# Clearing whole column tiles of 128 partitions ahead of the first moments, with weight rows of zero under them

**Profile.** One profiled execution on the slowest core, in us unless ns is written; L12 is line 12 of the kernel. 1 busy time (PEld: TensorE's weight loads), 2 busy tenths in 40 slices (PEclk: granted clock), 3 DMA queues, 4 the chain that ended last, 5 costly groups with the idle time before them and its releaser, 6 DMA issues.

```text
span 171.5 us, 3168 instructions
## 1 busy us (share of the span) xinstructions
PE 158.3 (92%) x1124; PEld 119.6 (70%) x1129; DVE 140.6 (82%) x250; ACT 103.7 (60%) x186; POOL 48.8 (28%) x62
## 2 busy tenths in 40 slices
PE   0899999999999999799988999999999999999992
PEld 0736676557989656679964676786887878887861
DVE  3886688599996699998787985999888895999972
ACT  2122138343054357257696979796897689989641
POOL 7589995000000089600515012012415000000000
PEclk9999999999996999999999999999999999999999
DMA  5999000000000000000000009500000003841102
GB/s 148 368 306 399 13 4 0 0 6 4 0 0 0 0 4 2 0 0 0 4 0 2 2 10 272 216 0 0 2 4 0 0 0 105 257 137 31 31 0 61
DMA packets 5233, 10.23 MB, mean 60 GB/s; under 512 B 627, under 2 KB 2287, under 8 KB 4962
## 3 DMA queue, kind: packets, MB, share of 16 engines
q1 hardware_dynamic: 4902, 9.74, 17.2%
q10 hardware_dynamic: 316, 0.29, 0.6%
HBM read 9.47 MB, written 0.56 MB: 58 GB/s over the span
## 4 chain that ended last, share of the span: by engine, by line
PE 71%; DVE 15%; issue 4%; ACT 2%; POOL 2%; DMA 2%; POOLq 1%; DVEq 0%; ACTq 0%
PE ps L1530 63%; PE ps L1817 2%; DVE room L1173 2%; DMA x_sb<-in_x 2%; PE ps L1597 2%; POOL rstd L582 1%; DVE room L1180 1%; DVE sq L1225 1%; DVE st L1076 1%; POOL rstd L580 1%; POOLq L94 1%; DVE room L1358 1%; ACT sq L783 1%; DVE xcT L1210 1%; DVE room L1070 1%
## 5 line engine op out<-in xcount | busy, mean ns | idle before, releaser
L886 ACT ACTIVATE room<-ps,consts_sb 128x512 f32<-128x512 f32 x36 | 23.3, 682 | 1.2 <-PE ps L1530 0.7
L1370 DVE TENSOR_TENSOR low<-room,high 128x1024 fp32r<-128x1024 f32 (+1 forms) x20 | 22.1, 1112 | 2.3 <-ACT high L902 1.9
L902 ACT ACTIVATE high<-room 128x1024 fp32r<-128x1024 f32 (+1 forms) x20 | 19.1, 970 | 4.0 <-PE ps L1530 2.4
L580 POOL TENSOR_SCALAR rstd<-mv 128x1 f32<-128x1 f32 (+4 forms) x13 | 5.5, 425 | 44.2 <-DVE mv L1281 31.1
L1530 PE MATMUL ps<-zeros 128*128 128x512 bf16 x46 | 16.8, 467 | 0.6 <-issue 0.6
L1530 PE MATMUL ps<-xf_hi,w_hi 128*128 128x512 f32 x36 | 16.3, 452 | 0.0
L1358 DVE TENSOR_TENSOR room<-room,gates 128x1024 f32<-128x1024 f32 (+1 forms) x13 | 14.7, 1137 | 0.7 <-ACT room L886 0.7
L582 POOL TENSOR_TENSOR rstd<-rstd,minus_half 128x1 f32<-128x1 f32 (+4 forms) x18 | 14.7, 817 | 1.9
L1530 PE MATMUL ps<-high,w_hi 128*128 128x512 f32 x36 | 14.6, 406 | 0.0
L592 POOL TENSOR_SCALAR xn<-x_sb,mv,rstd 128x128 f32<-128x128 f32 x8 | 14.5, 1825 | 0.0
L1530 PE MATMUL ps<-xf_lo,w_hi 128*128 128x512 f32 x36 | 14.4, 403 | 0.0
(11 more groups left out here) (211 smaller groups left out, 376.9 us busy)
## 6 DMA issues: line engine op xcount, KB each, us to landing
gates<-gate_rows SPq DMA_DIRECT2D x12, 256.0 KB, 5.6
moe_w_sb<-in_moe_w SPq DMA_DIRECT2D x2, 1152.0 KB, 11.6
ffn_hids<-gate_rows SPq DMA_DIRECT2D x4, 256.0 KB, 3.9
pr<-in_ctx SPq DMA_DIRECT2D x1, 576.0 KB, 6.2
out<-acc SPq DMA_DIRECT2D x8, 64.0 KB, 1.6
ffn_hids<-in_bias SPq DMA_DIRECT2D x1, 434.7 KB
late_sb<-in_late SPq DMA_DIRECT2D x1, 404.0 KB, 10.7
x_sb<-in_x SPq DMA_DIRECT2D x1, 320.0 KB, 3.7
```

Source lines behind the costliest of these rows:

```text
L580: step(pool.tensor_scalar(dst, src, scale, eps, ALU.mult, ALU.add))
L886: act.activation(hidden_at(q), ps[:, z_bank(q), :], ACT.Gelu, bias=cols_sb[:, i:i + 1]).then_inc(moe_h_ready, 1)
L902: act.activation(split_part(high, h, e, a, z), hidden_part(h, e, a, z), ACT.Copy).then_inc(high_ready, 1)
L1370: dve.tensor_tensor(split_part(low, h, e, a, z), hidden_part(h, e, a, z), split_part(high, h, e, a, z).bitcast(F32), ALU.subtract).then_in ...
```

**Old kernel.**

| what | value |
|---|---|
| median of three runs (lowest to highest) | 168.97 us (168.23 to 174.58) |
| span of the profiled execution | 171.5 us |
| mean granted TensorE clock in it | 0.990 of full speed |
| PE busy | 158.3 us (92%) |
| DVE busy | 140.6 us (82%) |
| ACT busy | 103.7 us (60%) |
| POOL busy | 48.8 us (28%) |
| share of PE in the chain that ended last | 71% |
| share of DVE in it | 15% |

**Task.**

```python
x0 = layernorm(x)                                  # 1024 x 128
xi = rmsnorm(x0 @ down_w + down_b, norm1_w)        # 1024 x 64
for xb, window, shift in ((xi[:, :32], 10, 5), (xi[:, 32:], 20, 10)):
    xp = roll(pad(xb to a multiple of window), -shift)   # pad with zeros
    qkv = xp.reshape(windows, window, 32) @ qkv_w + qkv_b
    ...                                            # attention inside each window, proj, up
```

**Change tried.** Both column tiles become 128 partitions high, and so does the tile of the q, k, v weights, whose 95 further rows are zeros that come with its load. A column tile is first filled whole with ones, and then its margins in the 32 channel rows are cleared; before, only one row was filled with ones, after the margins. Partitions 33 to 127 of the column tiles hold ones and meet weights of zero. The margins of branch 0 move ahead of the first moments.

```diff
-        qkvw_sb = sb("qkvw_sb", [C + 1, 2, QKV])
+        qkvw_sb = sb("qkvw_sb", [P, 2, QKV])
...
-        winT = [room[0:C + 1, 0:HALVES * XCOLS],
-                prT[0:C + 1].rearrange("p a n -> p (a n)")[:, 0:HALVES * XCOLS]]
+        winT = [room[:, 0:HALVES * XCOLS],
+                prT[:].rearrange("p a n -> p (a n)")[:, 0:HALVES * XCOLS]]
...
             def win_margins(b):
                 a, z = BRANCHES[b]["first"]
                 cut = BRANCHES[b]["windows"][0] * BRANCHES[b]["w"] - a
+                step(dve.memset(winT[b], 1.0))
+                settle()
                 dve.memset(winT[b][0:C, 0:a], 0.0)
                 dve.memset(winT[b][0:C, a + cut:XCOLS + z + cut], 0.0)
                 dve.memset(winT[b][0:C, XCOLS + z + T:2 * XCOLS], 0.0).then_inc(win_clear, 1)
-                dve.memset(winT[b][C:C + 1, :], 1.0).then_inc(win_clear, 1)
...
             win_margins(1)
+            win_margins(0)
             x_moments(0)
-            win_margins(0)
             x_moments(1)
...
     def grouped(n, groups):
         w = np.concatenate([attn(f"qkv{n}_w"), attn(f"qkv{n}_b")[None]], 0)
-        return w.reshape(C + 1, 3, groups, -1, HD).transpose(0, 2, 1, 4, 3).reshape(C + 1, QKV)
+        w = w.reshape(C + 1, 3, groups, -1, HD).transpose(0, 2, 1, 4, 3).reshape(C + 1, QKV)
+        return np.concatenate([w, np.zeros((P - C - 1, QKV), f)], 0)
```

More of the change, by code:

```diff
@@ L694, in window_cols @@
                 act.wait_ge(win_ps[b], h + 1)
-                act.wait_ge(win_clear, 4)
+                act.wait_ge(win_clear, 2)
                 act.wait_ge(ld_vec, 16)
@@ L1104, in window_cols20 @@
             def window_cols20():
-                dve.wait_ge(win_clear, 4)
+                dve.wait_ge(win_clear, 2)
                 dve.wait_ge(win_ps[1], 1)
@@ L1606, in qkv_rows @@
                     pe.wait_ge(ld_qkvw, 16)
-                    pe.wait_ge(win_clear, 4)
+                    pe.wait_ge(win_clear, 2)
                     pe.wait_ge(xi_taken, 2)
```

**Outcome.** The kernel now needs 0.56% less time.

The kernel after took 167.54 us (median of 20 runs, 166.88 to 169.26). Over 20 runs, the three of before the change among them, the kernel before took 170.49 us (167.19 to 174.97). The ratio is 0.9944, with a 95% interval of 0.9917 to 0.9971; it compares only runs within 1.5% of their kernel's fastest, which leaves out 13 of the 20 runs of before and none of after, so the medians of all runs (1.7% apart) are given beside it.

A forecast was written before the change was run, and what follows sets the result against it. The prediction took the chain to run through VectorE where the change acts, with GpSimd then the limit; 168.97 less 0.4 (earlier clear) and 0.3 us (row changes) gave 168.3 us, between 166.9 and 169.6 us.

The forecast's parts named there:

- About 0.4 us reaches the transposes: VectorE's chain: clearing branch 0 during the wait for x, with GpSimd then the limit, brings transposes and products about 0.4 us.
- GpSimd's 0.41 us of idle time ahead of its next root: GpSimd, root at 10.83 us: only 0.41 us of idle before it, limiting what the earlier clear brings to about 0.4 us.
- I put 0.3 us on the chain: TensorE, early groups: 128 rows save 0.3 us if part of the idle is the price of changing to 33 and back.
- The idle times of 0.62 and 0.33 us around the first products: TensorE: 0.62 us idle before the products' weight loads, 0.33 us before the matmuls over zeros behind them.
- the forecast 0.7 us: Whole kernel: the gain made of 0.4 us from the earlier clear and 0.3 us from the early groups' row changes.
- The products keep their count and columns, so I expect the 2.57 us to stay: TensorE, first q, k, v products: reading 128 partitions leaves their time at 2.57 us.
- The way that was named to a slower end: TensorE: products over 128 partitions overlap less between column groups, 20% on four groups, some 2 us, ending near 170.3 us.
- Later groups overlap a full VectorE and give nothing: TensorE's later product groups: saving the row changes there gains nothing, as VectorE is full meanwhile.
- the sum: Whole kernel: 168.97 - 0.4 - 0.3 = 168.3 us.

**Why the prediction was right or wrong.**

The main cause of the outcome is TensorE's clock. Where the q, k, v products of the second half read 33 partitions, it fell behind them in three of four traces; where they read 128, in none of four. That reading 128 partitions saves time is shown by the operands alone: the changed kernel with only the products' operands cut back to 33 partitions took 172.55 us (six runs, 171.16 to 172.82), as the kernel before did on that chip (172.16 us), while the changed kernel with only its clear put back, and 128 partitions read, took 167.69 us there (167.61 to 169.54). With 33 partitions in the second half alone the kernel took 171.38 us, and the granted clock was 0.64 between 48 and 57 us; with 33 in the first half alone it took 168.41 us, and that clock stayed 1.00. Over all runs of the changed kernel and its variants, 11 of 12 took 170.44 us or more with 33 partitions in the second half, and 43 of 44 took 169.69 us or less with 128. The 33 partitions don't force the fall: the kernel before, with seven matmuls over zeros put at the head of TensorE's list, read 33 in the second half and kept the clock at 1.00 from 45 to 55 us in an execution of 168.37 us.

The other part of the gain between the two profiled executions, the clock's early rise, is not explained by what the products read. In after the clock was up by 11.6 us, ahead of the first product at 14.47 us, and with both halves cut back to 33 partitions it was up by 12.0 us. Why it rose only after 25.7 us in the trace of before stays open. So does the fall between 22 and 26 us, which came in one trace with 33 partitions read in both halves and in one with 128, and how much of the 2.95 us between the medians comes from the rise and how much from the falls.

- "About 0.4 us reaches the transposes", from clearing branch 0 ahead of the first moments: its steps were right in part, the size is not borne out. As predicted, the fill of 128 partitions took the same 1.12 us as one partition, it fitted into VectorE's wait for x, and GpSimd, which began the second root at 8.96 us before and after, gave little of it on. But GpSimd's 0.41 us of idle time ahead of its next root closed in only two of the five traces with the clear ahead. The transposes began 0.33 us earlier than in before. Yet from the first moments to the normalised channels, these five traces took 7.74 to 7.95 us, and the one with the clear put back took 7.90, so no gain from the earlier clear stands out. The time hardly shows one either: 167.69 us with the clear put back, 167.54 us without, not timed side by side.
- "I put 0.3 us on the chain" for the change between 128 rows and 33: wrong. The idle times of 0.62 and 0.33 us around the first products, from which it was read, were not a price of row counts. With both halves' operands back at 33 partitions and the clock up, the first products started 0.42 us after the start of the matmul over zeros ahead of them (14.22 to 14.64), and in after the trace shows 14.09 to 14.51, also 0.42. So 0.3 of the forecast 0.7 us had the wrong source.
- "The products keep their count and columns, so I expect the 2.57 us to stay": right. The 160 weight loads took 2.60 us over 128 partitions. The way that was named to a slower end, less overlap between column groups, did not occur in these products: their matmuls took 2.68 us over 128 partitions and 2.69 over 33.
- "Later groups overlap a full VectorE and give nothing": wrong. With only the second half's products back at 33 partitions the kernel took 171.38 us, against 167.54 us with 128 in both halves. The 20 products ahead of the fall took as long over 33 partitions as over 128 (1.38 and 1.36 us); the 16 matmuls of another kind that came soon behind them took 4.58 us against 2.40.
- The step that failed is the one under both of these: the sum has no term for TensorE's clock. It took every duration of the profile as given, at one clock, and asked of the 128 partitions only what the products themselves would cost. Yet in the trace of before the matmul over zeros took 634 ns until after 25.7 us and 390 ns at 28.5 us, and the granted clock was 0.69 between 50 and 55 us. The stretches that hold the late rise and the fall make 4.43 and 1.63 of the 6.4 us between the two profiled executions, with whatever else they hold.
- The number came out near, and that is luck: 168.3 us was forecast, 167.54 us measured, inside 166.9 to 169.6 us. The range was built around a gain of 0.7 us over one median of before; the ratio of 0.9944 makes 0.95 us of 168.97 us, and the medians of all 20 runs differ by 2.95 us. The kernel before reaches 167.1 to 167.2 us in its best runs, so there is little between the kernels in such runs; the change makes them the rule.

The Trainium skill, "TensorE: Matmul & The Clock Gate", section "What's actually happening", says that the throttled clock is the default and that activity releases it. The traces agree with the default: all start at the lower pace, 634 ns for the matmul over zeros. The same page's section "HAM oscillation — how this bites in real kernels" puts the falls down to idle gaps between groups of matmuls. For the later fall the traces don't bear that out: in before TensorE was busy for 5.00 of the 5.00 us from 45 to 50 us, and the next 5 us were granted 0.69; with 128 partitions it was busy for 4.84 of the 5.00 us, less, and was granted 1.00 in both stretches. The fall between 22 and 26 us did come behind idle time, 0.60 us with 33 partitions read in both halves and 1.07 us with 128 and seven matmuls over zeros ahead, but 0.59 us with 33 in the first half alone brought none.

Open is also which property counts: the 95 further partitions hold ones and meet weights of zero, and neither another content nor a number of partitions between 33 and 128 was tried. The kernel after itself was not timed beside these runs. The two kernels closest to it, the one with its clear put back and the one with seven matmuls over zeros ahead, took 167.69 and 168.16 us on the chip where the one with 33 partitions took 172.55 us.

**What to carry to other kernels.**

A product over few partitions can cost nothing itself and still cost what follows, through the clock: here, filling the unused partitions with ones over weights of zero was free on TensorE (2.68 against 2.69 us for the first products) and kept the median at 167.69 instead of 172.55 us. Before summing durations, compare one matmul of fixed shape along the trace: where its duration changes as from 634 to 390 ns here, the clock is a term of the sum, and the column of the granted clock could not show it before its first change. Before crediting an edit with a rise or a fall, see whether the edited instructions ran ahead of it. When the runs of a kernel spread by over 4%, as 167.19 to 174.97 us here, ask first what the spread is made of.

**What the runs showed of the hardware that was not expected.**

- The clock fell while TensorE was almost always busy (8.78 of 9 us), behind products of 33 partitions (granted 0.64 between 48 and 57 us), and stayed at 1.00 behind the same products over 128. It fell so in three of four traces with 33 partitions there, and in none of four with 128.
- Seven matmuls over zeros in 3.17 us, from 1.30 us on in the kernel before, followed by 0.15 us of idle time and the first real work, did not bring the clock up: seven more from 9.15 us on still took 3.39 us.
- The moment of the rise differs widely: by 11.6 us in the trace of after, by 12.0 us in that of the changed kernel with 33 partitions read, between 15.58 and 19.00 us in that of before with seven matmuls over zeros ahead, after 25.7 us in that of before.
